# Second attention of a four-layer kernel: query and key projections of a later unit moved behind the score products and exponentials

**Trace summary.** One profiled execution on the slowest core, in us unless ns is written; L12 is line 12 of the kernel. 1 busy time (PEld: TensorE's weight loads), 2 busy tenths in 40 slices (PEclk: granted clock), 3 DMA queues, 4 the chain that ended last, 5 costly groups with the idle time before them and its releaser, 6 DMA issues.

```text
span 1151.8 us, 18380 instructions
## 1 busy us (share of the span) xinstructions
PE 1068.4 (93%) x6720; PEld 727.6 (63%) x6720; DVE 665.9 (58%) x1413; ACT 588.1 (51%) x1186; POOL 177.8 (15%) x515
## 2 busy tenths in 40 slices
PE   1899999999999999999999998968887699999998
PEld 1566666666666666666766655644444478888887
DVE  5666666656656566666556647556665565444443
ACT  0466666656666656666566643046665432222222
POOL 4321211112111112111111100024222000000000
PEclk9999999999999999999999997579999799999999
DMA  6000000000000000000000002000000000000001
GB/s 151 1 1 1 1 1 1 2 1 1 1 1 1 1 1 1 1 1 2 1 1 1 1 1 63 1 0 1 1 1 1 1 1 20 19 19 19 19 20 37
DMA packets 22752, 11.49 MB, mean 10 GB/s; under 512 B 7841, under 2 KB 22289, under 8 KB 22673
## 3 DMA queue, kind: packets, MB, share of 16 engines
q1 hardware_dynamic: 19553, 8.86, 3.0%
q10 hardware_dynamic: 3120, 1.57, 0.5%
HBM read 9.38 MB, written 1.05 MB: 9 GB/s over the span
## 4 chain that ended last, share of the span: by engine, by line
PE 86%; DVE 7%; ACT 4%; issue 2%; DMA 1%; POOL 0%; SPq 0%; DVEq 0%; ACTq 0%
PE ps L512 16%; PE ps L473 12%; PE ps L486 11%; PE ps L788 7%; PE ps L494 4%; PE ps L780 4%; PE ps L782 4%; PE ps L781 4%; PE ps L415 2%; PE ps L416 2%; PE ps L417 2%; PE ps L452 2%; PE ps L612 2%; ACT pT L917 2%; PE ps L675 1%
## 5 line engine op out<-in xcount | busy, mean ns | idle before, releaser
L1141 DVE TENSOR_REDUCE nmax<-ps 128x1 f32<-128x666 f32 x256 | 206.0, 846 | 94.6 <-PE ps L473 94.6
L845 ACT ACTIVATE prob<-ps,nmax 128x666 f32<-128x666 f32 x256 | 207.4, 820 | 11.5 <-DVE nmax L1141 11.5
L512 PE MATMUL ps<-pT,v 128*64 128x512 f32 x768 | 192.4, 609 | 0.7 <-DVE big L1160 0.7
L486 PEld LDWEIGHTS ps<-consts,prob 128*128 128x128 f32 x1024 | 110.0, 141 | 107.9 <-ACT prob L845 67.3
L1154 DVE COPY pT<-ps 128x512 f32<-128x512 f32 x128 | 88.6, 692 | 149.3 <-PE ps L486 149.3
L473 PE MATMUL ps<-qk 64*128 64x334 f32 x1536 | 155.6, 334 | 1.2 <-issue 0.8
L861 ACT COPY pT<-ps 128x512 f32<-128x512 f32 x128 | 75.0, 586 | 154.9 <-PE ps L496 154.9
L486 PE MATMUL ps<-consts,prob 128*128 128x128 f32 x1024 | 141.0, 280 | 4.8 <-DVE v L1128 4.6
L473 PEld LDWEIGHTS ps<-qk 64*128 64x128 f32 x1536 | 119.6, 189 | 36.3 <-issue 26.8
L1447 POOL COPY prob_tail<-prob 128x26 f32<-128x26 f32 x256 | 53.1, 207 | 401.0 <-ACT prob L845 401.0
L1005 ACT ACTIVATE pT<-ps 128x512 f32<-128x512 f32 x64 | 38.3, 598 | 132.3 <-PE ps L782 125.9
(11 more groups left out here) (199 smaller groups left out, 1550.8 us busy)
## 6 DMA issues: line engine op xcount, KB each, us to landing
v<-in_L_ffn_w_dram SPq DMA_DIRECT2D x8, 176.0 KB, 2.3
v<-in_L_ffn_v_dram SPq DMA_DIRECT2D x8, 176.0 KB, 2.3
big<-in_L_xattn_Wkv_dram ACTq DMA_DIRECT2D x2, 512.0 KB, 9.7
v<-in_L_ffn_w_dram SPq DMA_DIRECT2D x16, 64.0 KB, 2.3
out_dram<-big SPq DMA_DIRECT2D x4, 256.0 KB, 2.3
x<-in_x_dram SPq DMA_DIRECT2D x1, 768.0 KB, 10.1
big<-in_L_xattn_Wq_dram ACTq DMA_DIRECT2D x1, 512.0 KB, 5.8
wo<-in_L_xattn_Wo_dram SPq DMA_DIRECT2D x1, 512.0 KB
```

Source lines behind the costliest of these rows:

```text
L486: last = tr(ps[:, T0 + h, k * P:(k + 1) * P], prob[:, t % 3, h, k * P:(k + 1) * P], ident)
L512: last = mm(ps[DH0 * h:DH0 * h + DH0, PVB, :], v0[:, u // VP % 2, k, P * (u % VP) + DH0 * h:P * (u % VP) + DH0 * h + DH0], pT[:, u % 2, i, ...
L845: af(prob[:, t % 3, h, :].rearrange("p (c k) -> p c k", c=2), scores_view(h), ACT.Exp, bias=nmax[:, t % 3, h:h + 1], accum_out=den[:, t % ...
L1141: rd(nmax[:, t % 3, h:h + 1], scores_view(h), AX.XY, ALU.max, negate=True).then_inc(s["m_done"], 1)
```

**Timings so far.**

| what | value |
|---|---|
| median of 3 runs (lowest to highest) | 1154.03 us (1151.92 to 1155.2) |
| the profiled execution, its span | 1153.61 us, 1151.8 us |
| TensorE matmul, VectorE, ScalarE, GpSimd busy in 800 to 830 us | 24.87, 18.96, 21.26, 7.89 us of 30 |
| granted TensorE clock, 754 to 770 us and 800 to 830 us | 0.66 and 1.00 |
| a unit's first maximum product (L646), start in two units in a row | 821.89 and 829.63 us |
| value tails of a batch on GpSimd (L1480), at 818.95 us, once in four units, ahead of that unit's spreads | 1.34 us |

**Reference program.**

```python
# query = layernorm(x): (4, 512, 128); key = value = ctx: (4, 154, 128); 16 heads of 8
Q = split_heads(query @ Wq + bq)
K = split_heads(key @ Wk + bk)
V = split_heads(value @ Wv + bv)
scores = einsum('bhqd,bhkd->bhqk', Q, K) / sqrt(8)
scores = where(mask == 0, -1e9, scores)
attn = softmax(scores, axis=-1)
out = einsum('bhqk,bhkd->bhqd', attn, V)
x = x + out.transpose(0, 2, 1, 3).reshape(B, S, D) @ Wo + bo
```

**Change tried.** On TensorE the query projection goes from ahead of `scores1(u, 2)` to behind `scores1(u, 3)`, and the key projection from behind `scores1(u, 3)` to behind `scores1(u, 4)`, just ahead of `pv1(u)`. On ScalarE both copies go behind all exponentials of the unit. On VectorE, from unit 0 on, all four maxima come ahead of the joins of queries and keys; in the two units that fill the pipeline the fourth stays behind them.

```diff
@@ PE, unit1
                 if ahead:
                     max1(z, 0)
-                if next_one:
-                    q1_proj(y)
                 if now:
                     scores1(u, 2)
                 if ahead:
@@
                 if now:
                     scores1(u, 3)
                 if next_one:
-                    kv1_proj(y)
+                    q1_proj(y)
                 if ahead:
                     max1(z, 2)
                 if now:
                     scores1(u, 4)
+                if next_one:
+                    kv1_proj(y)
+                if now:
                     pv1(u)
@@ ACT, unit1
                     exps1(u, 1)
                     exps1(u, 2)
+                if now:
+                    exps1(u, 3)
+                    exps1(u, 4)
                 if y < UNITS1:
                     q1_split(y)
-                if now:
-                    exps1(u, 3)
-                if y < UNITS1:
                     k1_split(y)
-                if now:
-                    exps1(u, 4)
@@ DVE, unit1
                     take_max1(z, 0)
                     take_max1(z, 1)
+                    take_max1(z, 2)
+                if z < UNITS1 and u >= 0:
+                    take_max1(z, 3)
                 if y < UNITS1:
                     q1_slots(y)
-                if z < UNITS1:
-                    take_max1(z, 2)
                 if y < UNITS1:
                     if y % GH == 0:
                         v1_spread(y // GH)
                     k1_slots(y)
-                if z < UNITS1:
+                if z < UNITS1 and u < 0:
                     take_max1(z, 3)
```

**Effect.** Slower: a run takes 2.6% more time than it did.

The kernel went from 1152.97 to 1181.76 us (medians of 4 runs each), a ratio of 1.0256 with a 95% interval of 1.0217 to 1.0295: 28.8 us slower. Its profiled execution took 1182.53 us with a span of 1180.7 us.

The account below looks back on a forecast made before the run. No engine was taken to be full; a loop through all engines sets the pace. Ten units give 10 us, three value units 6.5, two filling units about 1: 17 us in all, so 1171 us, range 1160 to 1182.

Parts of the forecast that it names:

- the shorter loop: Second attention, loop through all engines, 8.45 us a unit: loses query copy (1.26 us) and projection; copy alone worth up to 16 us.
- a second loop: First maximum product to the next, through value products, fourth maximum, joins and spreads: estimated 9.6 us a unit against 8.45.
- The sum of the loop: Second attention: maximum steps, products, joins, spreads and hand-overs add to 9.6 us a unit; losses over units, 17 us in all.
- three units that also spread values: GpSimd's value tails of 1.34 us and VectorE's value copies come ahead of the spreads: about 2.2 us each, 6.5 us.
- the first two: The two units that fill the pipeline project later: about 1 us.
- the clock, priced at nothing: TensorE's granted clock could fall in the new gaps and add to the loss; no size given.
- The other side: Joins end early enough that spreads stay hidden; loop loses the whole copy, 13 times 1.26 us: 1138 us; chance of faster 0.10.

**Why the size was wrong and the direction right.**

**The main cause.** The change puts VectorE's joins of queries and keys behind the fourth maximum, and the product of that maximum stands behind the value products on TensorE. So the key spreads on GpSimd start later, and the next unit's first maximum product, which waits for them, leaves TensorE idle for 0.8 to 2.2 us in most units. With VectorE's new order alone in the kernel before, the time was 1181.3 us against 1152.8; with only the fourth maximum put back behind the joins in the changed kernel, it was 1162.9 instead of 1181.8. That VectorE's order alone costs as much as the whole change is a coincidence: alone, it leaves the query copy in the loop and the granted clock over 800 to 890 us at 0.98; in the changed kernel the copy stands behind the exponentials and the clock is 0.89.

**That the shorter loop would not pay.** The prediction held that taking the 1.26 us query copy out of one loop through all engines would be worth up to 16 us, and that a second loop, through joins and spreads, would take its place. The second loop did take its place; the 16 us were not seen. With VectorE's order alone and the copy still in the loop, the last ten of the second attention's units took 102.4 us; with the copy out of it as well, and the clock held up by filling the waits, they took 97.9. The granted clock over 810 to 910 us was 0.97 and 1.00, so the removal of the copy and the projection shows there with at most about 4.5 us, a fraction of what the longer loop costs.

**The sum of the loop.** The prediction summed 9.6 us a unit against 8.45, 2.2 us more in each of three units that also spread values, and 1 us in the first two: 17 us in all. Its own difference, 9.6 less 8.45, is 1.15 us or more, while it went on with 0.9 to 1.1 for ten units; with 1.15 the sum would have been 19. In the run whose waits were filled with small products, so that the granted clock was 1.00 from 770 us on, the units, counted from the addition that closes one unit's maxima to the next, spanned 144.75 us against 128.05 before: 16.7 us. That the totals lie so close is partly luck, as the terms missed both ways. Units 6 to 8 took 9.3 to 9.6 us, only 0.7 to 0.9 more than before. The three with values took 10.45, 11.38 and 11.37 us against 8.03, 8.47 and 8.46, 2.4 to 2.9 us more: besides the value tails on GpSimd, TensorE in two of them waits for VectorE's value copies ahead of its side work (products that finish an earlier batch), a wait the sum had left out (1.89 us in the changed kernel, until 834.28 us).

**The step that failed: the clock, priced at nothing.** "A lower granted clock in the new gaps could add to it" stood in the prediction without a number, and the forecast time of 1171 us had nothing for it. It was worth 10.9 to 14.9 us: with its waits filled by products that nothing reads the kernel took 1170.9 us, as changed 1181.8 us when first measured and 1185.8 us when measured again on the chip of the filled one. The trace of the changed kernel shows how. Its granted clock was 0.89 in 800 to 890 us, where that of before was 0.98, and behind many waits the products run at 1.2 instead of 2.4 GHz for some microseconds: a query projection takes 1.91 us instead of 1.02. Unit 4 took 11.57 us with such a stretch and 10.03 us in the run with the waits filled; unit 8 took 8.99 us in one execution of the changed kernel, with its query projection at 1.02 us, and 10.55 us in another, with 1.91. The trace of before already had the price at either level: a query projection took 2.07 us at 763.18 us, in the stretch at 0.66, and 1.02 us at 822.25 us, at 1.00.

The Trainium skill, "TensorE: Matmul & The Clock Gate", section "HAM oscillation — how this bites in real kernels", describes a matmul kernel in which TensorE waits for a DMA in each turn of a loop, loses its clock in each turn and starts the next part cold. The trace agrees in kind, with waits for GpSimd and 1.91 against 1.02 us for the same projection. It does not agree everywhere: with VectorE's order alone TensorE waited 1.2 to 2.2 us in each unit from 800 to 860 us, and the granted clock there was 1.00.

**The other side.** The prediction's way to a faster kernel was that the joins end early enough to keep the spreads hidden, for 1138 us. With the fourth maximum put behind the joins that nearly holds, and the wait falls to 0.54 us or less in most units, yet the time was 1162.9 us, 10 us above the kernel before: the later copies on ScalarE hold the joins back in turn. That last part is read from the trace and not shown by a run of its own.

**What to carry to other kernels.**

When work is moved behind other work on every engine at once, follow each moved result to the engine that needs it next: here the way through GpSimd had 0.8 us of slack and was put back by more than that, and VectorE's order alone cost 28.5 us. A new wait of TensorE in each turn of a loop has a second price, the granted clock behind it; take it from stretches of the same trace at either level, and put it into the sum and the range. Filling the wait with products that nobody reads tells that price apart from the wait itself.

**What the runs showed of the hardware.**

- The clock can be held up by work that serves nothing: with the waits filled the granted clock went from 0.89 to 1.00 over 800 to 890 us. Filling 1.06 us of each wait brought only 0.94, and 1181.0 us instead of 1181.8.
- The length of the wait does not decide alone. With VectorE's order alone TensorE waited 1.2 to 2.2 us at the place where it waited 0.8 to 2.2 us in the changed kernel, and yet the granted clock from 800 to 860 us was 1.00 there and 0.89 here. What differs was not found.
- Where the clock falls changes from one execution to the next: the changed kernel's two traces had 0.89 and 0.84 over 800 to 890 us, and spanned 159.9 and 162.3 us from the first to the last of the same 16 additions.
